# Rotary keys in one multiplication and an accumulating transfer, with a new order of the attention loop

## What was changed

A block of keys is multiplied straight out of its PSUM bank by cosine and by signed sine in one VectorE operation that writes two halves of a tile, `prod`. Two transfers issued by GpSimd then add the sine half, with neighbouring partitions exchanged, onto the cosine half. The copy of the keys by ScalarE goes. The low parts of keys and of weights in the loop move from GpSimd to VectorE, the copy of the turned output moves from VectorE to ScalarE, and the order within the loop body is new on TensorE, ScalarE and VectorE. The sign of the sine is exchanged between even and odd partitions.

```diff
-        keyT = [sb(f"keyT{b}", M) for b in range(B)]
-        swapT = [sb(f"swapT{b}", M) for b in range(B)]
-        ksum = [sb(f"ksum{b}", M) for b in range(B)]
+        prod = [sb(f"prod{b}", 2 * M) for b in range(B)]
+        ksum = [prod[b][:, 0:M] for b in range(B)]
...
# SyncE: swap_halves and its calls removed; stage_values(p + 1, 0) now ahead of load_weights(experts, 1)
# GpSimd
+            def add_swapped(p, b):
+                pool.wait_ge(rope_m, 2 * p + b + 1)
+                for c in range(2):
+                    pool.dma_start(prod[b][c::2, 0:M], prod[b][1 - c::2, M:2 * M],
+                                   accum_op=ALU.add).then_inc(k_sw[b], 16)
...
             w_low(1)
+            add_swapped(0, 0)
+            add_swapped(0, 1)
             k_low(0, 0)
             k_low(0, 1)
-            with pool.Fori(0, PAIRS - 2) as p:
-                pool_body(p)
-            pool_body(PAIRS - 2, last=True)
+            add_swapped(1, 0)
+            add_swapped(1, 1)
+            for p in range(2, PAIRS):
+                add_swapped(p, 0)
+                add_swapped(p, 1)
# ScalarE: k_copy and its calls removed
             def k_high(p, b):
-                act.wait_ge(k_sum, 2 * p + b + 1)
+                act.wait_ge(k_sw[b], 2 * 16 * (p + 1))
                 need(act, sc_ps, 2 * (2 * p - 2 + b) + 2)
...
             def act_body(p, first=False, ahead=2):
-                if ahead:
-                    k_copy(p + 1, 1)
                 exps(p, 0)
-                if first:
+                exps(p, 1, (0,))
+                if ahead >= 2:
                     w_high(p + 2)
                 if ahead:
+                    q_high(p + 1)
                     k_high(p + 1, 0)
-                if ahead >= 2 and not first:
-                    w_high(p + 2)
-                exps(p, 1, (0,))
-                if ahead:
-                    q_high(p + 1)
+                if not first:
+                    o_copy(p - 1, 0)
                 exps(p, 1, (1,))
-                if ahead >= 2:
-                    k_copy(p + 2, 0)
+                if not first:
+                    o_copy(p - 1, 1)
                 if ahead:
                     k_high(p + 1, 1)
# VectorE: rotate removed; k_low and w_low as they were on GpSimd
+            def times_rope(p, b):
+                dve.wait_ge(k_ps, 2 * p + b + 1)
+                need(dve, k_l, 2 * p + b - 1)
+                v.tensor_tensor(out=prod[b][:, :].rearrange("p (n m) -> p n m", n=2),
+                                in0=kbank[b][:, :].unsqueeze(1).broadcast_to([P, 2, M]),
+                                in1=rope[:, :].rearrange("p (n m) -> p n m", n=2), op=ALU.mult).then_inc(rope_m, 1)
...
             def dve_body(p, first=False, ahead=2):
+                clip(p, 0, (0,))
                 if not first:
-                    divide(p - 1, 0)
-                if ahead:
-                    rotate(p + 1, 0)
-                clip(p, 0)
-                if not first:
-                    o_copy(p - 1, 0)
                     divide(p - 1, 1)
-                if ahead:
-                    rotate(p + 1, 1)
+                clip(p, 0, (1,))
                 clip(p, 1, (0,))
+                if ahead >= 2:
+                    w_low(p + 2)
                 if ahead:
                     q_low(p + 1)
-                if not first:
-                    o_copy(p - 1, 1)
+                    k_low(p + 1, 0)
                 clip(p, 1, (1,))
+                divide(p, 0)
+                if ahead >= 2:
+                    times_rope(p + 2, 0)
+                if ahead:
+                    k_low(p + 1, 1)
+                if ahead >= 2:
+                    times_rope(p + 2, 1)
# TensorE
             def pe_body(p, first=False, ahead=2):
                 scores(p, 0)
                 if not first:
-                    turn_o(p - 1, 0)
                     weighted(p - 1, 1)
+                scores(p, 1)
                 if ahead:
                     queries(p + 1)
-                scores(p, 1)
+                if not first:
+                    turn_o(p - 1, 0)
+                weighted(p, 0)
+                if ahead >= 2:
+                    keys(p + 2, 0)
                 if not first:
                     turn_o(p - 1, 1)
-                if ahead >= 2:
-                    keys(p + 2, 0)
-                weighted(p, 0)
                 if ahead >= 2:
                     keys(p + 2, 1)
# waits on the bank of the keys: k_cp replaced by rope_m
```

More of the change, by code:

```diff
@@ L269, in flamingo_kernel @@
         wv_h, wv_l, w_h, w_l, v_ps, v_a, v_d = (sem(n) for n in ("wv_h", "wv_l", "w_h", "w_l", "v_ps", "v_a", "v_d"))
-        k_ps, k_cp, rope_m, k_sum, k_h, k_l, q_ps, q_h, q_l = (sem(n) for n in (
-            "k_ps", "k_cp", "rope_m", "k_sum", "k_h", "k_l", "q_ps", "q_h", "q_l"))
+        k_ps, rope_m, k_sum, k_h, k_l, q_ps, q_h, q_l = (sem(n) for n in (
+            "k_ps", "rope_m", "k_sum", "k_h", "k_l", "q_ps", "q_h", "q_l"))
         v_st = [sem(f"v_st{b}") for b in range(B)]
@@ L353, in _ @@
             sp.dma_start(downb[:, :], downb_in).then_inc(ld["db"], 16)
[L355 to L359, removed]
             def load_weights(j, half):
@@ L382, in sp_body @@
             def sp_body(p, first=False, ahead=2, experts=None):
-                if ahead:
-                    swap_halves(p + 1, 1)
                 if not first:
@@ L390, in sp_body @@
                     load_biases(experts)
-                if ahead >= 2:
-                    swap_halves(p + 2, 0)
+                if ahead:
+                    stage_values(p + 1, 0)
                 if experts is not None:
                     load_weights(experts, 1)
-                if ahead:
-                    stage_values(p + 1, 0)
             sp.dma_start(wo[:, :], wo_in).then_inc(ld["wo"], 16)
-            swap_halves(0, 0)
-            swap_halves(0, 1)
             sp.dma_start(small[:, :], small_in).then_inc(ld["small"], 16)
-            swap_halves(1, 0)
             sp.wait_ge(cst, CST_V)
@@ L469, in k_low @@
                 pool.wait_ge(k_h, 2 * p + b + 1)
-                pool.tensor_tensor(out=k_lo[b][:, :], in0=ksum[b][:, :], in1=k_hi[b][:, :].bitcast(F32),
+                pool.tensor_tensor(out=k_lo[b][:, :], in0=ksum[b], in1=k_hi[b][:, :].bitcast(F32),
                                    op=ALU.subtract).then_inc(k_l, 1)
@@ L474, in w_low @@
                 pool.wait_ge(w_h, p + 1)
-                pool.tensor_tensor(out=w_lo[:, :], in0=wkq[:, bass.ds(p * 2 * P, 2 * P)], in1=w_hi[:, :].bitcast(F32),
-                                   op=ALU.subtract).then_inc(w_l, 1)
+                pool.tensor_tensor(out=w_lo[:, :], in0=wkq[:, p * 2 * P:(p + 1) * 2 * P],
+                                   in1=w_hi[:, :].bitcast(F32), op=ALU.subtract).then_inc(w_l, 1)
+            def add_swapped(p, b):
[3 more added lines that the diff above has]
+                                   accum_op=ALU.add).then_inc(k_sw[b], 16)
             pool.wait_ge(cst, CST_ALL)
@@ L579, in ctx_out @@
                                          scale=vec[:, V_CTXG:V_CTXG + 1]).then_inc(done, 1)
[L581 to L585, removed]
             ctx_out(0)
@@ L591, in _ @@
                                      ACT.Copy).then_inc(wv_h, 1)
-            k_copy(0, 0)
             ctx_out(1)
@@ L599, in k_high @@
             def k_high(p, b):
-                act.wait_ge(k_sum, 2 * p + b + 1)
+                act.wait_ge(k_sw[b], 2 * 16 * (p + 1))
                 need(act, sc_ps, 2 * (2 * p - 2 + b) + 2)
-                nc.scalar.activation(k_hi[b][:, :], ksum[b][:, :], ACT.Copy).then_inc(k_h, 1)
+                nc.scalar.activation(k_hi[b][:, :], ksum[b], ACT.Copy).then_inc(k_h, 1)
             def q_high(p, src=bK):
@@ L625, in exps @@
                                          scale=ATT_SCALE).then_inc(exp_s, 1)
-            k_copy(0, 1)
             for i in (0, 1):
@@ L637, in _ @@
                 v_copy(i)
-            k_copy(1, 0)
             for i in (12, 13):
@@ L641, in _, with o_copy @@
             k_high(0, 1)
+            def o_copy(p, b):
+                act.wait_ge(o_tr, 2 * p + b + 1)
+                nc.scalar.activation(oT[:, bass.ds(p * T + b * S, S)], bT[:, 0:S], ACT.Copy).then_inc(oT_s, 1)
             def act_body(p, first=False, ahead=2):
-                if ahead:
-                    k_copy(p + 1, 1)
                 exps(p, 0)
-                if first:
+                exps(p, 1, (0,))
+                if ahead >= 2:
                     w_high(p + 2)
                 if ahead:
+                    q_high(p + 1)
                     k_high(p + 1, 0)
-                if ahead >= 2 and not first:
-                    w_high(p + 2)
-                exps(p, 1, (0,))
-                if ahead:
-                    q_high(p + 1)
+                if not first:
+                    o_copy(p - 1, 0)
                 exps(p, 1, (1,))
-                if ahead >= 2:
-                    k_copy(p + 2, 0)
```

(64 more changed lines are left out.)

## The computation

```python
def apply_rope(x, cos, sin):
    d2 = x.shape[-1] // 2
    x1, x2 = (x[..., :d2], x[..., d2:])
    return jnp.concatenate([x1 * cos - x2 * sin, x2 * cos + x1 * sin], axis=-1)
lat = layer_norm(latents, ln_lat_g, ln_lat_b)
ctx = layer_norm(context, ln_ctx_g, ln_ctx_b)
q = (lat @ Wq).reshape(b, n, HEADS, DHEAD).transpose(0, 2, 1, 3)
k, v = jnp.split(ctx @ Wkv, 2, axis=-1)          # both reshaped to heads
k = apply_rope(k, cos[None, None], sin[None, None])
attn = jnp.einsum('bhnd,bhsd->bhns', q, k) * scale
attn = jax.nn.softmax(jnp.clip(attn, -11.0, 11.0), axis=-1)
out = jnp.einsum('bhns,bhsd->bhnd', attn, v)
return out.transpose(0, 2, 1, 3).reshape(b, n, INNER) @ Wo + bo
...
# then a routed feed-forward of 16 experts, a slot attention of 3 iterations, and a gated feed-forward
```

## Where the time went without the edit

| what | before |
|---|---|
| measured time, median of 3 | 276.96 us |
| the profiled execution's own time | 274.69 us |
| its span in the trace | 272.9 us |
| TensorE matmul busy | 227.2 us (83%) |
| VectorE busy | 198.7 us (73%) |
| ScalarE busy | 132.4 us (48%) |
| GpSimd busy | 75.7 us (28%) |
| VectorE cosine product, L936, mean | 842 ns, 16 times |
| VectorE sine product, L937, mean | 791 ns, 16 times |
| VectorE sum, L941, shortest / median / longest | 691 / 693 / 1661 ns, 16 times |
| GpSimd low part of the keys, L470, mean | 1430 ns, 16 times |

### Profiler output for the unedited kernel

The page is one execution under the profiler, slowest core; times in us unless marked ns, Lnnn a source line. Parts: engine busy times, 40 slices in busy tenths (PEclk is TensorE's granted clock), DMA queues, the critical chain, the costliest instruction groups (busy, mean ns, idle before and its releaser), DMA issues.

```text
span 272.9 us, 6332 instructions
## 1 busy us (share of the span) xinstructions
PE 227.2 (83%) x2296; PEld 171.4 (63%) x2296; DVE 198.7 (73%) x451; ACT 132.4 (48%) x279; POOL 75.7 (28%) x101
## 2 busy tenths in 40 slices
PE   0489979899899999998764999999769879889644
PEld 0267757678687788986213366556558758668434
DVE  2987976998999998616799857767365466466592
ACT  2466666575656756303421245444434656646513
POOL 3575151332416433002642023533231010020020
PEclk9999999999999999999976899999999999999967
DMA  6815399979232232104999517000000000000001
GB/s 189 323 40 213 116 250 287 286 259 282 91 118 95 77 118 80 41 2 157 319 302 297 161 37 271 2 0 2 0 0 1 2 1 0 0 0 0 0 0 38
DMA packets 10626, 30.42 MB, mean 111 GB/s; under 512 B 1632, under 2 KB 2416, under 8 KB 10480
## 3 DMA queue, kind: packets, MB, share of 16 engines
q1 hardware_dynamic: 10608, 30.18, 34.7%
HBM read 21.46 MB, written 0.26 MB: 80 GB/s over the span
## 4 chain that ended last, share of the span: by engine, by line
PE 56%; DVE 21%; ACT 8%; issue 6%; DMA 5%; POOL 1%; SPq 1%; DVEq 0%; ACTq 0%; POOLq 0%
PE bS L1273 26%; PE bV L1273 12%; PE bK L1273 6%; DMA swapT<-keyT 3%; PE bR L1273 3%; DVE work L1079 2%; DVE top L1077 2%; ACT e L793 2%; PE bT L1273 2%; PE bT L1539 2%; DMA x_t<-in_x 1%; PE bT L1378 1%; DVE nmx L1168 1%; DVE swapT L937 1%; PE bS L1547 1%
## 5 line engine op out<-in xcount | busy, mean ns | idle before, releaser
L624 ACT ACTIVATE ex<-bS 128x1024 f32<-128x1024 f32 x32 | 31.9, 1026 | 10.1 <-PE bS L1273 10.1
L1273 PEld LDWEIGHTS bV<-vals,ex 128*64 128x64 f32 x960 | 29.2, 138 | 3.7 <-issue 3.7
L1273 PE MATMUL bV<-vals,ex 128*64 128x65 f32 x960 | 31.3, 223 | 0.0
L470 POOL TENSOR_TENSOR k_lo<-ksum,k_hi 128x512 fp32r<-128x512 f32 x16 | 22.9, 1430 | 24.1 <-ACT k_hi L602 24.1
L958 DVE TENSOR_SCALAR ex<-ex 128x1024 f32<-128x1024 f32 x32 | 27.1, 864 | 2.7 <-ACT ex L624 2.7
L539 POOL TENSOR_TENSOR ps_t<-onehot,sighalf 128x128 f32 (+1 forms) x32 | 16.3, 540 | 35.9 <-PE bS L1547 28.0
L1273 PE MATMUL bS<-wexp,xin 128*64 128x512 f32 x64 | 20.3, 644 | 0.5 <-ACT xin L728 0.5
L1273 PE MATMUL bS<-q_hi,k_hi 64*128 64x256 f32 x128 | 20.1, 304 | 0.5 <-issue 0.5
L1273 PE MATMUL bS<-q_hi,k_lo 64*128 64x256 f32 x128 | 18.5, 279 | 0.0
L1273 PE MATMUL bS<-q_lo,k_hi 64*128 64x256 f32 x128 | 18.4, 278 | 0.0
L936 DVE TENSOR_TENSOR keyT<-keyT,rope 128x512 f32<-128x512 f32 x16 | 13.5, 842 | 5.0 <-DMA swapT<-keyT 5.0
(11 more groups left out here) (304 smaller groups left out, 566.1 us busy)
## 6 DMA issues: line engine op xcount, KB each, us to landing
wexp<-in_wexp SPq DMA_DIRECT2D x16, 768.0 KB, 6.5
vals<-v_sb SPq DMA_DIRECT2D x16, 260.0 KB, 2.3
swapT<-keyT SPq DMA_DIRECT2D x32, 128.0 KB, 2.1
wexp<-in_bexp SPq DMA_DIRECT2D x16, 256.0 KB, 7.5
small<-in_small SPq DMA_DIRECT2D x1, 1160.0 KB, 5.3
wkq<-in_wkq SPq DMA_DIRECT2D x1, 896.0 KB, 8.0
ctx_t<-in_ctx SPq DMA_DIRECT2D x2, 256.0 KB, 4.0
wv<-in_wv SPq DMA_DIRECT2D x1, 512.0 KB, 5.0
```

Of the source, the lines that this page charges most:

```text
L470: pool.tensor_tensor(out=k_lo[b][:, :], in0=ksum[b][:, :], in1=k_hi[b][:, :].bitcast(F32), op=ALU.subtract).then_inc(k_l, 1)
L624: nc.scalar.activation(ex[b][:, d * 4 * S:(d + 1) * 4 * S], bS[d][:, :], ACT.Exp, scale=ATT_SCALE).then_inc(exp_s, 1)
L1273: return nc.tensor.matmul(o, a, b, start=start, stop=stop)
```

## Measured

The kernel now needs 2.0% more time.

The changed kernel takes 281.74 us at the median of 10 runs (278.16 to 283.31), and the kernel before 275.57 us beside it. The ratio of the two is 1.0198, with a 95% interval of 1.015 to 1.0245.

A forecast was written before the change was run, and what follows sets the result against it. The prediction took TensorE to bound mid-attention, with VectorE nearly as full. From 277.0 us it took 2.8 for early-pair waits and 1.5 for start-up waits, and added 1 for ScalarE's first-sum wait: 273.7 us, range 269.5 to 279.0.

The forecast's parts named there:

- 10.84 us per pair is a floor: Attention loop: TensorE's work is only reordered, so query products cannot come closer than 10.84 us per pair.
- It can give back the waits alone: Early attention: the gain is limited to 2.8 us of pair waits plus part of the start-up waits.
- An addition of similar length hides: Attention loop: sum needed about 7 us after the products; plain swap lands in 2.1 us, 5.35 us under load.
- The terms of the start-up: Start of attention: 1.5 us of waits given back, 1 us charged for ScalarE waiting for the first sum.
- The 2.8 us for the waits of the early pairs: Early pairs, 57.07 to 80.17 us: pitch falls from 11.55 to 10.84 us over 4 pairs, giving back 2.8 us.
- The strongest way to the other side: Each pair: additions over 7 us stall ScalarE's exponentials, 1 us for 7 pairs, about 281 us; slower overall 0.25.
- the multiplication straight from the bank: VectorE, per block of keys: one operation of twice the size, estimated at 1.2 to 1.6 us.
- VectorE's load: Attention loop: VectorE loses more operations than it gains and ends somewhat below its present load.
- its stretched operations: VectorE in the loop: stretching (0.69 us sum taking up to 1.66 us) should go, as GpSimd no longer computes there.

## Afterwards

### Why the prediction was wrong

It forecast 273.7 us with a range up to 279.0 us, and the change measured 281.74 us, 2.0% slower than before.

**The main cause is a wait that the new order turned into a circle.** The prediction said that the change "leaves TensorE's work as it is and only reorders it, so 10.84 us per pair is a floor. It can give back the waits alone". This is the step that failed: it put the new waits that a reordering can make at nothing. VectorE's division by the softmax sums waits until TensorE has turned (transposed) the block one before, though the tile that it overwrites was last read two blocks before. The new order puts that turn behind the second scores and the next queries, and the clip that TensorE needs for the weighted values stands behind the division on VectorE. So a pair took 11.65 us from one set of query products to the next. With the wait moved to the tile's true last reader a pair took 10.19 us, and the ratio to the kernel before went from 1.0198 to 0.9886 (281.74 to 274.03 us). With the wait kept and only the turn put back in its old place a pair took 10.35 us and the kernel 275.03 us. In these pairs no engine was busy throughout: from 79 to 90 us of the trace TensorE was busy for 9.62 us and VectorE for 7.37. In the traces the attention grew by 6.6 us, and 4.3 us of them lie behind the third pair's first scores, where every pair waits in this way.

**10.84 us was no floor.** It was what a pair took in the old order without waits. The same products need 10.19 us in the new one once nothing stops them. In the chains a turn of the output went from 0.37 to 0.22 us and the second key products from 0.89 to 0.69 us. The turns of 0.22 us follow directly on key or query products, those of 0.37 us on scores or weighted values; no run tests why.

**"An addition of similar length hides" held late and failed early.** Late in the loop the additions cost nothing: with plain copies in their place the pair still took 11.65 us. But five of the 32 additions, all in the early pairs beside the experts' loads, took 8.0 to 9.1 us. ScalarE waited 4.1 us for one of them and TensorE was idle for 3.03 us. After that idle time its granted clock fell to 1.2 GHz, so that 24 score products took 2.21 us, not 1.63, and the weighted values behind them 3.01 us, not 2.02. With copies in place of additions the ratio was 1.0031, so this start is worth about 1.0198 - 1.0031 = 1.7% in the kernel as changed. That is a second cause, beside the first, whose repair was worth 1.0198 - 0.9886 = 3.1%. The two shares do not simply add, and either repair alone takes back most of the loss or all of it. With the wait loosened, the early pairs ran into the loads again; only with the loads behind the attention as well did a pair take 10.19 us from early on.

**The terms of the start-up had the wrong sign.** The prediction gave back 1.5 us of start-up waits and charged 1 us for ScalarE's wait for the first sum, 0.5 us sooner in all. The second pair's scores began 1.4 us later instead (42.11 us, not 40.73), and the fallen clock, which the sum left out, cost a further 0.58 + 0.99 = 1.6 us right behind. The 2.8 us for the waits of the early pairs were not given back either, as a pair took 11.65 us. That term took the 11.55 us of two pairs for four; the four pairs of the kernel before whose query products lie between 32.61 and 80.10 us took 11.87 us each.

**The strongest way to the other side had the right time by chance, and the wrong mechanism.** It named 281 us, by transfers of over 7 us that stall ScalarE in each pair. Transfers of that length came in the early pairs only. The loss in each pair came from the division's wait.

**What was right:** the multiplication straight from the bank took 1.21 to 1.23 us (1.2 to 1.6 us had been estimated), VectorE's load fell from 198.7 to 181.0 us, and its stretched operations went: the clip's longest fell from 1774 to 695 ns, its mean from 864 to 686 ns. By the Trainium skill, "SBUF — State Buffer", section "SBUF: two separate sides", VectorE and GpSimd share a pair of ports that, for certain VectorE operations, whichever starts first holds for its whole instruction; the traces agree, with the clip of 1774 ns beside GpSimd's subtraction of the keys (82.94 to 84.68 us) before, and no clip over 695 ns once those subtractions had left the loop. All this was slack, not the path.

### What to carry to other kernels

When an instruction moves on one engine, list every wait on it in the other engines' written orders, and ask whether each is as late as the data allow: here a wait one step too strict cost VectorE nothing in the old order, and in the new one it closed a circle in which TensorE and VectorE were idle for part of every pair. A fall in one engine's busy time (here VectorE's, by 17.7 us) says nothing by itself; follow the chain from the engine that sets the pitch. Measure a transfer beside the loads that run at that time, since one that hides at 3.6 us may not at 9 us, as in the early pairs here.

### What the runs showed of the hardware

- An accumulating transfer of 64 rows of 2 KB inside the on-chip memory took GpSimd 1.19 us to issue and 3.6 us to land at the median, a plain one from the same queue 0.55 and 2.2 us. By the Trainium skill, "DMA: Bandwidth & Descriptors", section "Anatomy of one DMA — SWDGE (gpsimd) path", a transfer takes about 2.0 us plus its bytes over 436 GB/s, which gives an estimate of 2.3 us here; the plain one agrees with its 2.2 us, the accumulating one lies 1.3 us above.
- Beside the experts' loads single additions took up to 9.1 us in the changed kernel (11.0 us at most over all runs) and single copies up to 8.5 us, against 5.5 us at most for an addition with the loads behind the attention. Holding the loads back for one pair gained nothing that could be measured (281.07 against 281.74 us), as they then met the next pairs' transfers.
